# Cross-attention on one core: sums of the exponentials taken by ScalarE, their reciprocals spread by GpSimd and turned by TensorE, in a new order of steps

## The chip, the cores and the metric

One core of one Trainium2 chip runs the whole program: TensorE (PE), VectorE (DVE), ScalarE (ACT), GpSimd (POOL) and the DMA queue of SyncE (SP). The metric is the device time of one execution in microseconds. Before the change it is 1871.25 us, the median of three runs (1869.41 to 1875.81).

## What is computed

Two layers on 32 batches of 64 tokens, 256 wide, each layer with a cross-attention, a mixing stage and a feed-forward stage; all in float32. The change concerns only the two cross-attentions, which read 256 keys a batch. The first has a mask, the second none:

```python
qh = _split_heads(q @ Wq.T + bq)
kh = _split_heads(k @ Wk.T + bk)
vh = _split_heads(v @ Wv.T + bv)
attn = jnp.einsum('bhqc,bhkc->bhqk', qh, kh) * SCALE
attn = jnp.where(mask == 0, -jnp.inf, attn)
attn = jax.nn.softmax(attn, axis=-1)
out = jnp.einsum('bhqk,bhkc->bhqc', attn, vh)
...
x = x + _L0_xattn_ref(_layernorm(x, axis=-1), ctx_1024, ctx_1024, mask_1x1xSxS2_ik0, L0_xattn_Wq, ...)
```

There are 16 heads of 16 channels. The softmax divides by the sum of 256 exponentials, for each head and query.

## The kernel before

The program is six stages one after another: masked cross-attention, delta rule, routed attention, unmasked cross-attention, self-attention with routing, experts. Between stages there is a barrier of all engines. The function `cross_attention` writes both cross-attentions. It goes over 16 tiles of 128 queries (two batches of 64). Each engine runs a fixed list of steps, written out by hand in `CROSS_ORDERS`: in a word such as `K1.2` the letter is the step, the digits its part, and the number behind the point how many tiles it is ahead. The list is repeated once a tile, so several tiles are under way at once. Engines wait for each other by counting semaphores. `stage_turns` numbers those steps of PE that write the one PSUM bank `stage_ps`: each waits until the result before it has been copied out.

The steps of tile u:

- `xn` (DVE) normalises, `x` (PE, L344) transposes, and DVE copies to `xnT` (L494); `Q` (PE, L351) makes queries, ACT adds the bias (L433), POOL spreads them so that each head has its own rows (`spread`, L474) and adds the output bias to the residual (`bo`, L469).
- `K0`, `K1` (PE, L357) make keys, copied out by ACT (L439); `W0`, `W1` (PE, L365) make values, copied out by DVE (L502). Queries, keys and values all go through `stage_ps`.
- `S0`, `S1` (PE, L375), one for each half of the heads, write four score banks; `M` (DVE, L511, masked L516) takes the maxima, `E` (ACT, L449) the exponentials, in two instructions a step, 16 a tile. In the unmasked stage `E` reads the score bank itself, so the next `S` waits for it; in the masked one `M` writes a copy in SBUF.
- `T` (PE, L385), eight a tile with four transposes each, turns the exponentials; `c` copies them out: bank 0 by DVE (L523), bank 1 by ACT (L456).
- `A0` to `A3` (PE, L398) multiply them with the values: 16 products each, which take 32 columns of the array, four at a time. `Z` (PE, L410) multiplies them with ones (`parones`) in the same way, so that each sum of exponentials stands 16 times, once beside each channel that it divides, in the other half of bank `out_ps`.
- `mul` (DVE) takes the reciprocal of all 256 columns (L527) and multiplies (L530), which gives `outT`; `O` (PE, L418) is the output product, again in `stage_ps`; `R` (DVE, L535) adds it to the residual; `stats` (L539) prepares the next normalisation.

The line numbers are those of the kernel before; the changed kernel's are given with the change.

## Time and profile before

| | us |
|---|---|
| median of three runs | 1871.25 |
| the profiled execution | 1878.98 |
| its span, first to last instruction | 1877.2 |
| masked cross-attention, first and last product | 20.1 and 357.0 |
| unmasked cross-attention, first and last product | 1159.8 and 1486.4 |
| one tile in the steady part, masked and unmasked | 19.60 and 19.16 |

The profile is one execution with the hardware's profiler. Busy time is when an engine computes; waiting for semaphores is not in it. Matmuls overlap, so the time that a step of PE takes is read here from its start to the start of the next step, which is shorter than its printed duration. Most float32 products are recorded twice. A granted clock of 1.00 is TensorE's upper level of 2.4 GHz.

### The profile page before, as it was taken

How to read it: one execution, taken by the hardware profiler on the slowest of the kernel's cores; microseconds unless marked ns; L12 is line 12 of the kernel's file. 1: busy time of each engine (PE TensorE's matmuls, PEld its weight loads, DVE VectorE, ACT ScalarE, POOL GpSimd, SP SyncE). 2: the span in 40 equal slices, each digit the busy share in tenths (PEclk: the TensorE clock that was granted, in tenths of full speed). 3: DMA queues.
4: the chain of work that ended last, by engine and by line, in shares of the span. 5: the costliest groups of instructions: out<-in, count | busy, mean ns of one | idle time of the engine just before them, and what ended most of it. 6: DMA issues, size and time to landing. Idle time of an engine off the chain costs nothing. (4 is left out here: it accounts for less than half of the span.)

```text
span 1877.2 us, 43691 instructions
## 1 busy us (share of the span) xinstructions
...
## 2 busy tenths in 40 slices
...
DMA packets 55700, 98.58 MB, mean 53 GB/s; under 512 B 7760, under 2 KB 32720, under 8 KB 55504
## 3 DMA queue, kind: packets, MB, share of 16 engines
...
q14 instruction: 53, 0.43, 0.1%
...
## 5 line engine op out<-in xcount | busy, mean ns | idle before, releaser
L1140 PE MATMUL switch_m_ps<-switch_held_wqkv,switch_xnT 128*128 128x384 f32 x1024 | 362.9, 493 | 0.0
L1140 PEld LDWEIGHTS switch_m_ps<-switch_held_wqkv,switch_xnT 128*128 128x128 f32 x1024 | 190.8, 193 | 137.2 <-issue 47.7
L1299 DVE SCALAR_TENSOR_TENSOR switch_qkv<-switch_m_ps,switch_route,switch_qkv 128x384 f32<-128x384 f32 x240 | 148.3, 618 | 113.5 <-PE switch_m_ps L1140 112.0
L1793 PEld LDWEIGHTS moe_h_ps<-moe_xsT,moe_w 128*128 128x128 f32 x1280 | 151.7, 195 | 2.0
L1793 PE MATMUL moe_h_ps<-moe_xsT,moe_w 128*128 128x128 f32 x1280 | 151.8, 278 | 0.0
L385 PE MATMUL x_turn_ps<-res_ident,x_probs 128*128 128x128 f32 x1024 | 142.8, 275 | 4.5 <-DVE x_probsT L523 2.4
L1803 PE MATMUL moe_y_ps<-moe_held_w,moe_hiddenT 128*128 x640 | 144.6, 379 | 0.0
L1357 DVE SCALAR_TENSOR_TENSOR res_x<-switch_o_ps,switch_route,res_x 128x256 f32<-128x256 f32 x256 | 123.9, 484 | 34.0 <-PE switch_o_ps L1179 26.6
L385 PEld LDWEIGHTS x_turn_ps<-res_ident,x_probs 128*128 128x128 f32 x1024 | 118.1, 141 | 32.3 <-issue 19.7
L357 PE MATMUL x_stage_ps<-x_ctxT,x_weights_wk 128*128 128x512 f32 x256 | 132.6, 643 | 7.7 <-ACT x_queries L433 3.0
L1179 PE MATMUL switch_o_ps<-switch_held_wo,switch_headT 128*128 128x512 f32 x256 | 130.6, 604 | 0.6 <-ACT switch_headT L1218 0.4
L365 PE MATMUL x_stage_ps<-x_weights_wv,x_ctxT 128*128 128x256 f32 x512 | 128.1, 394 | 3.3 <-DVE x_values L502 1.7
L1803 PEld LDWEIGHTS moe_y_ps<-moe_held_w,moe_hiddenT 128*128 128x128 f32 x640 | 118.6, 190 | 14.5
L474 POOL TENSOR_TENSOR x_qspread<-x_queries,x_weights_parscale 128x256 f32<-128x256 f32 x64 | 37.9, 613 | 535.4 <-ACT x_queries L433 535.4
L1826 ACT ACTIVATE moe_hiddenT<-moe_h_ps 128x512 f32<-128x512 f32 x80 | 47.8, 597 | 245.5 <-PE moe_h_ps L1793 245.5
L456 ACT ACTIVATE x_probsT<-x_turn_ps 128x512 f32<-128x512 f32 x128 | 76.4, 597 | 137.0 <-PE x_turn_ps L385 136.9
L502 DVE TENSOR_TENSOR x_values<-x_stage_ps,x_weights_bv 128x256 f32<-128x256 f32 x128 | 48.4, 420 | 115.9 <-PE x_stage_ps L365 115.9
L449 ACT ACTIVATE x_probs<-x_score_ps,x_negpeak 128x256 f32<-128x256 f32 x256 | 102.4, 498 | 28.5 <-DVE x_negpeak L511 28.4
L365 PEld LDWEIGHTS x_stage_ps<-x_weights_wv,x_ctxT 128*128 128x128 f32 x512 | 94.3, 194 | 22.7 <-ACT x_keysT L439 4.7
L449 ACT ACTIVATE x_probs<-x_masked,x_negpeak 128x256 f32<-128x256 f32 x256 | 108.4, 502 | 0.0
L516 DVE CUSTOM_DVE_ANT_0 x_masked<-x_score_ps,x_unmask 128x256 f32<-128x256 f32 x256 | 92.8, 419 | 13.6 <-PE x_score_ps L375 13.6
L523 DVE COPY x_probsT<-x_turn_ps 128x512 f32<-128x512 f32 x128 | 87.8, 686 | 18.9 <-PE x_turn_ps L385 18.9
...
## 6 DMA issues: line engine op xcount, KB each, us to landing
...
moe_xs<-rows,moe_held_source POOLq DMA_INDIRECT x40, 5.3
```

The costliest lines, as they stand in the source:

```text
L357: mm = nc.tensor.matmul(stage_ps[:, :], wk[:, k, n * P:(n + 1) * P], ctxT[p][:, k, :], start=k == 0, stop=k == KC - 1)
L365: mm = nc.tensor.matmul(stage_ps[:, i * DIM:(i + 1) * DIM], ctxT[p][:, k, at:at + P], wv[:, k, :], start=k == 0, stop=k == KC - 1)
L385: mm = nc.tensor.transpose(turn_ps[j][:, at:at + P], probs[n // BPT][:, 2 * j + i, n % BPT, k * P:(k + 1) * P], res.ident[:])
L449: ins = nc.scalar.activation(probs[n][:, j, b, :], scores, ACT.Exp, bias=negpeak[n][:, j, b:b + 1], scale=1.0 if mask is None else -1.0)
L516: ins = nc.vector.tensor_tensor_reduce(masked[n][:, j, b, :], score_ps[j][:, b * KEYS:(b + 1) * KEYS], unmask[:, :], 1.0, HUGE, ALU.add, A ...
L523: nc.vector.tensor_copy(probsT[:, n, 0:2, :, :].rearrange("p r k q -> p (r k q)"), turn_ps[0][:, :]).then_inc(s.turned[0], 1)
L1140: mm = nc.tensor.matmul(m_ps[e % M_BANKS][:, 0:3 * FFN_HEAD], xnT[:, u, k, :], wqkv[:, e, k, :], start=k == 0, stop=k == KC - 1)
L1179: nc.tensor.matmul(o_ps[n % O_BANKS][:, :], headT[:, :], wo[:, O_PER * n:O_PER * (n + 1), :].rearrange("p e c -> p (e c)"), start=True, st ...
L1299: ins = nc.vector.scalar_tensor_tensor(qkv[u % 2][:, :], product, weight, qkv[u % 2][:, :], ALU.mult, ALU.add)
L1357: nc.vector.scalar_tensor_tensor(row(res.x, t), o_ps[n % O_BANKS][:, i * DIM:(i + 1) * DIM], route[:, t, e:e + 1], row(res.x, t), ALU.mult ...
L1793: mm = nc.tensor.matmul(h_ps[n][:, f * P:(f + 1) * P], w1[j % EXPERT_WEIGHTS][:, k, at:at + P], xsT[j % 2][:, k, :], start=k == 0, stop=k ...
L1803: mm = nc.tensor.matmul(y_ps[j % 2][:, 0:DIM], hiddenT[j % 2][:, f, :], res.w2[:, bass.ds(e * FC + f, 1), :].rearrange("p a d -> p (a d)") ...
```

## The change

Each exponential also gives the sum over its 256 keys (`accum_out`), so 16 columns of `total` a tile. `I0` and `I1` (DVE, L545) take reciprocals of these sums alone, 128x8 for each half of the heads. `L0` and `L1` (POOL, L474) multiply each with a pattern of ones and zeros (`rowhead`), which repeats it over the channels of its head and clears the others: `share`. `Z` (PE, L409) is now four products of `share` with `fold` (two 64x64 identities, one above the other), which turn it and write 256 columns of `stage_ps`; so `Z` is an eighth step in that bank's turns. `D` (ACT, L456) copies it out to `scales`, and `mul` (DVE, L540) multiplies with that. All lists of steps are new. Other lines of the changed kernel: x L347, Q L354, K L360, W L368, S L378, T L388, A L401, O L416 on PE; Q L431, K L437, E L448, c L460 on ACT; W L513 on DVE.

```diff
     True: {
         "tensor": (
-            "T30.0 Q.2 T31.0 A1.0 A2.0 A3.0 Z.0 K0.2 S1.1 O.0 T00.1 K1.2 T01.1 T10.1 W0.2 A0.1 T11.1 W1.2 "
-            "T20.1 S0.2 x.3 T21.1").split(),
+            "T30.0 T31.0 x.2 A2.0 Q.2 A1.0 A3.0 K0.2 S1.1 O.0 T00.1 T01.1 K1.2 T10.1 T11.1 W0.2 S0.2 "
+            "T20.1 W1.2 A0.1 T21.1 Z.1").split(),
...
         "pool": (
-            "spread.4 bo.4").split(),
+            "L1.2 spread.4 bo.4 L0.3").split(),
...
     False: {
         "tensor": (
-            "T31.0 Q.2 A2.0 A1.0 Z.0 A3.0 K0.2 S1.1 O.0 T01.1 T00.1 K1.2 T11.1 T10.1 W0.2 A0.1 T20.1 W1.2 "
-            "T21.1 S0.2 x.3 T30.1").split(),
+            "T11.0 W0.1 A0.0 T20.0 W1.1 S0.1 T21.0 x.2 A1.0 Q.2 A2.0 T30.0 Z.0 T31.0 K0.2 A3.0 T00.1 K1.2 "
+            "S1.1 T01.1 O.0 T10.1").split(),
...
         "pool": (
-            "bo.3 spread.4").split(),
+            "L0.4 spread.5 L1.4 bo.5").split(),
...
-        self.sources["parscale"], self.sources["parones"] = a[f"parscale{layer}"], a["parones"]
+        self.sources["parscale"], self.sources["rowhead"] = a[f"parscale{layer}"], a["rowhead"]
+        self.sources["fold"] = a["small_ident"]
...
-        turns = stage_turns(orders["tensor"], ("x", "Q", "K", "W", "O"))
+        turns = stage_turns(orders["tensor"], ("x", "Q", "K", "W", "Z", "O"))
...
-        inverse, outT = st.sb("inverse", [P, DIM]), st.sb("outT", [P, KC, P])
+        total, inverse = ([st.sb(f"{n}{i}", [P, PAIRS, BPT]) for i in range(KC)] for n in ("total", "inverse"))
+        share, outT = [st.sb(f"share{i}", [P, BPT, PAIRS, STRIP]) for i in range(KC)], st.sb("outT", [P, KC, P])
+        scales = st.sb("scales", [P, DIM])
...
                     elif what == "Z":
-                        for i in range(2):
-                            pe.wait_ge(s.turned[i], GROUPS * (u + 1))
-                        after(pe, s.outT, u)
-                        for i in range(4):
-                            e, k = i // 2, i % 2
-                            for r in range(PAIRS):
-                                mm = nc.tensor.matmul(
-                                    out_ps[r * STRIP:(r + 1) * STRIP, DIM:].rearrange("p (g q) -> p g q", q=SEQ),
-                                    parones[:, e, :], probsT[:, :, r, k, e * SEQ:(e + 1) * SEQ],
-                                    start=i == 0, stop=i == 3)
-                        mm.then_inc(s.summed, 1)
+                        pe.wait_ge(s.share, KC * (u + 1))
+                        for g in range(GROUPS):
+                            mm = nc.tensor.matmul(stage_ps[:, g * SEQ:(g + 1) * SEQ],
+                                                  share[g // BPT][:, g % BPT, :, :].rearrange("p r c -> p (r c)"), fold[:, :],
+                                                  start=True, stop=True)
+                        mm.then_inc(s.full, 1)
...
                     elif what == "E":
                         act.wait_ge(s.peak, PAIRS * (KC * u + n) + j + 1)
                         after(act, s.turn[j // 2], GROUPS * (u - 1) + BPT * (n + 1))
+                        after(act, s.inverse, KC * (u - 1) + n + 1)
                         for b in range(BPT):
...
-                                                       scale=1.0 if mask is None else -1.0)
+                                                       scale=1.0 if mask is None else -1.0,
+                                                       accum_out=total[n][:, j, b:b + 1])
                         ins.then_inc(s.exp, 1)
+                    elif what == "D":
+                        act.wait_ge(s.full, turns["Z", u] + 1)
+                        after(act, s.outT, u)
+                        nc.scalar.activation(scales[:, :], stage_ps[:, 0:DIM], ACT.Copy).then_inc(s.free, 1)
...
-                    if what == "bo":
+                    if what == "L":
+                        pool.wait_ge(s.inverse, KC * u + n + 1)
+                        after(pool, s.full, turns["Z", u - 1] + 1 if u else 0)
+                        nc.gpsimd.tensor_tensor(share[n][:, :, :, :].rearrange("p b r c -> p r b c"),
+                                                inverse[n][:, :, :].unsqueeze(3).to_broadcast([P, PAIRS, BPT, STRIP]),
+                                                rowhead[:, :].unsqueeze(1).unsqueeze(1).to_broadcast(
+                                                    [P, PAIRS, BPT, STRIP]), ALU.mult).then_inc(s.share, 1)
+                    elif what == "bo":
...
                     elif what == "mul":
-                        dve.wait_ge(s.summed, SUMMED * (u + 1))
-                        nc.vector.reciprocal(inverse[:, :], out_ps[:, DIM:]).then_inc(s.inverse, 1)
-                        dve.wait_ge(s.inverse, u + 1)
+                        dve.wait_ge(s.summed, GROUPS * (u + 1))
+                        dve.wait_ge(s.free, turns["Z", u] + 1)
                         after(dve, s.full, turns["O", u - 1] + 1 if u else 0)
-                        nc.vector.tensor_tensor(whole(outT[:, :, :]), out_ps[:, 0:DIM], inverse[:, :],
+                        nc.vector.tensor_tensor(whole(outT[:, :, :]), out_ps[:, 0:DIM], scales[:, :],
                                                 ALU.mult).then_inc(s.outT, 1)
+                    elif what == "I":
+                        dve.wait_ge(s.exp, PAIRS * (KC * u + n + 1))
+                        after(dve, s.share, KC * (u - 1) + n + 1)
+                        nc.vector.reciprocal(inverse[n][:, :, :], total[n][:, :, :]).then_inc(s.inverse, 1)
...
-              "parones": ones_of, "block_mask": block_mask,
+              "rowhead": c[:, None] // SEQ == (np.arange(STRIP) // HEAD)[None, :], "block_mask": block_mask,
```

TensorE, one period of the masked stage, the first full one, before (`x_turn_ps` is T, `x_out_ps` A or Z, `x_score_ps` S, and `x_stage_ps` the shared bank, with the step told by what is read):

```order
L344 MATMUL x_stage_ps<-res_ident,x_xn 128x128 x2
L385 MATMUL x_turn_ps<-res_ident,x_probs 128x128 x8
L351 MATMUL x_stage_ps<-x_xnT,x_weights_wq 128x128 x4
L385 MATMUL x_turn_ps<-res_ident,x_probs 128x128 x4
L398 MATMUL x_out_ps<-x_probsT,x_values 32x64 x48
L410 MATMUL x_out_ps<-x_probsT,x_weights_parones 32x256 x16
L357 MATMUL x_stage_ps<-x_ctxT,x_weights_wk 128x512 x2
L375 MATMUL x_score_ps<-x_keysT,x_qspread 128x256 x8
L418 MATMUL x_stage_ps<-x_weights_wo,x_outT 128x256 x2
L385 MATMUL x_turn_ps<-res_ident,x_probs 128x128 x4
L357 MATMUL x_stage_ps<-x_ctxT,x_weights_wk 128x512 x2
L385 MATMUL x_turn_ps<-res_ident,x_probs 128x128 x8
```

And after:

```order
L409 MATMUL x_stage_ps<-x_weights_fold,x_share 128x64 x4
L388 MATMUL x_turn_ps<-res_ident,x_probs 128x128 x8
L347 MATMUL x_stage_ps<-res_ident,x_xn 128x128 x2
L401 MATMUL x_out_ps<-x_probsT,x_values 32x64 x16
L354 MATMUL x_stage_ps<-x_xnT,x_weights_wq 128x128 x4
L401 MATMUL x_out_ps<-x_probsT,x_values 32x64 x32
L360 MATMUL x_stage_ps<-x_ctxT,x_weights_wk 128x512 x2
L378 MATMUL x_score_ps<-x_keysT,x_qspread 128x256 x8
L416 MATMUL x_stage_ps<-x_weights_wo,x_outT 128x256 x2
L388 MATMUL x_turn_ps<-res_ident,x_probs 128x128 x8
L360 MATMUL x_stage_ps<-x_ctxT,x_weights_wk 128x512 x2
L388 MATMUL x_turn_ps<-res_ident,x_probs 128x128 x8
```

The transposes of a tile stand in pairs, Z has become whole-width and stands ahead of the last two T, and x has gone from before two T to before a single A.

TensorE in the unmasked stage, before, from x of one tile to W of the next:

```order
L344 MATMUL x_stage_ps<-res_ident,x_xn 128x128 x2
L385 MATMUL x_turn_ps<-res_ident,x_probs 128x128 x8
L351 MATMUL x_stage_ps<-x_xnT,x_weights_wq 128x128 x4
L398 MATMUL x_out_ps<-x_probsT,x_values 32x64 x32
L410 MATMUL x_out_ps<-x_probsT,x_weights_parones 32x256 x16
L398 MATMUL x_out_ps<-x_probsT,x_values 32x64 x16
L357 MATMUL x_stage_ps<-x_ctxT,x_weights_wk 128x512 x2
L375 MATMUL x_score_ps<-x_keysT,x_qspread 128x256 x8
L418 MATMUL x_stage_ps<-x_weights_wo,x_outT 128x256 x2
L385 MATMUL x_turn_ps<-res_ident,x_probs 128x128 x8
L357 MATMUL x_stage_ps<-x_ctxT,x_weights_wk 128x512 x2
L385 MATMUL x_turn_ps<-res_ident,x_probs 128x128 x8
```

And after:

```order
L347 MATMUL x_stage_ps<-res_ident,x_xn 128x128 x2
L401 MATMUL x_out_ps<-x_probsT,x_values 32x64 x16
L354 MATMUL x_stage_ps<-x_xnT,x_weights_wq 128x128 x4
L401 MATMUL x_out_ps<-x_probsT,x_values 32x64 x16
L388 MATMUL x_turn_ps<-res_ident,x_probs 128x128 x4
L409 MATMUL x_stage_ps<-x_weights_fold,x_share 128x64 x4
L388 MATMUL x_turn_ps<-res_ident,x_probs 128x128 x4
L360 MATMUL x_stage_ps<-x_ctxT,x_weights_wk 128x512 x2
L401 MATMUL x_out_ps<-x_probsT,x_values 32x64 x16
L388 MATMUL x_turn_ps<-res_ident,x_probs 128x128 x4
L360 MATMUL x_stage_ps<-x_ctxT,x_weights_wk 128x512 x2
L378 MATMUL x_score_ps<-x_keysT,x_qspread 128x256 x8
```

A1, A2 and A3 stood together around Z; now each stands alone, x and Q have one A between them, and the new Z stands between two single T with K behind.

ScalarE in the masked stage after the change (`x_total` are the sums, `x_scales` the copy D):

```order
L460 ACTIVATE x_probsT<-x_turn_ps 128x512
L448 ACTIVATE x_probs,x_total<-x_masked,x_negpeak 128x256 x2
L460 ACTIVATE x_probsT<-x_turn_ps 128x512
L456 ACTIVATE x_scales<-x_stage_ps 128x256
L460 ACTIVATE x_probsT<-x_turn_ps 128x512
L448 ACTIVATE x_probs,x_total<-x_masked,x_negpeak 128x256 x2
L431 ACTIVATE x_queries<-x_stage_ps,x_weights_bq 128x128 x2
L448 ACTIVATE x_probs,x_total<-x_masked,x_negpeak 128x256 x2
```

D stands between the copies c21 and c31, with one exponential step and the copy of the queries behind them.

## Rows read from the trace of the kernel before

**Rows 1.** Windows, one period of each stage: from:to, length, busy PE, PEld, DVE, ACT, POOL.
```profile
200.57:220.17 19.60, 19.45 (x278) 13.97 (x269) 13.22 (x47) 10.51 (x25) 1.87 (x4) 1.00 0.10 29
1251.03:1270.19 19.16, 19.16 (x264) 14.02 (x263) 12.65 (x22) 10.01 (x24) 1.88 (x3) 1.00 0.11 30
```

**Rows 2.** Windows, from K0 of tile 15 to the end of each stage.
```profile
320.22:357.00 36.78, 30.10 (x472) 21.26 (x468) 23.14 (x70) 16.76 (x37) 0.00 (x0) 1.00 0.01 2
...
1451.44:1486.50 35.06, 29.58 (x474) 21.39 (x468) 22.52 (x35) 14.90 (x35) 0.00 (x0) 1.00 0.12 42
```

**Rows 3.** Timeline of PE, masked: start, length, what, records. Z and K.
```profile
200.57 1.93 PE L410 MATMUL x_out_ps<-x_probsT,x_weights_parones 128*32 128x256 f32 x32
202.43 1.98 PE L357 MATMUL x_stage_ps<-x_ctxT,x_weights_wk 128*128 128x512 f32 x4
```

**Rows 4.** Timeline of PE, unmasked, from x to the T before W1.
```profile
1254.36 0.44 PE L344 MATMUL x_stage_ps<-res_ident,x_xn 128*128 128x128 f32 x2
1254.63 1.04 PE L385 MATMUL x_turn_ps<-res_ident,x_probs 128*128 128x128 f32 x8
1255.51 1.06 PE L351 MATMUL x_stage_ps<-x_xnT,x_weights_wq 128*128 128x128 f32 x8
1256.49 1.10 PE L398 MATMUL x_out_ps<-x_probsT,x_values 128*32 128x64 f32 x64
1257.41 1.91 PE L410 MATMUL x_out_ps<-x_probsT,x_weights_parones 128*32 128x256 f32 x32
1259.14 0.63 PE L398 MATMUL x_out_ps<-x_probsT,x_values 128*32 128x64 f32 x32
1259.70 1.98 PE L357 MATMUL x_stage_ps<-x_ctxT,x_weights_wk 128*128 128x512 f32 x4
1261.61 1.15 PE L375 MATMUL x_score_ps<-x_keysT,x_qspread 32*128 32x256 f32 x16
1262.69 1.13 PE L418 MATMUL x_stage_ps<-x_weights_wo,x_outT 128*128 128x256 f32 x4
1263.66 1.04 PE L385 MATMUL x_turn_ps<-res_ident,x_probs 128*128 128x128 f32 x8
1264.53 1.88 PE L357 MATMUL x_stage_ps<-x_ctxT,x_weights_wk 128*128 128x512 f32 x4
1266.25 1.04 PE L385 MATMUL x_turn_ps<-res_ident,x_probs 128*128 128x128 f32 x8
1267.19 1.99 PE L365 MATMUL x_stage_ps<-x_weights_wv,x_ctxT 128*128 128x256 f32 x8
1269.11 0.65 PE L398 MATMUL x_out_ps<-x_probsT,x_values 128*32 128x64 f32 x32
1269.70 0.66 PE L385 MATMUL x_turn_ps<-res_ident,x_probs 128*128 128x128 f32 x4
```

**Rows 5.** Timeline of the weight loads, self-attention stage.
```profile
1515.02 0.97 PEld L1510 LDWEIGHTS self_logit_ps<-moe_held_gate,self_normedT 128*128 128x128 f32 x8
```

**Rows 6.** Timeline of the weight loads, masked: those of K1 behind O and T.
```profile
207.13 0.30 PEld L357 LDWEIGHTS x_stage_ps<-x_ctxT,x_weights_wk 128*128 128x128 f32 x2 [0.39 <-DVE res_x L535]
```

**Rows 7.** Timeline of ACT, masked: six exponentials.
```profile
200.30 2.50 ACT L449 ACTIVATE x_probs<-x_masked,x_negpeak 128x256 f32<-128x256 f32 x6
```

**Rows 8.** Timeline of ACT, self-attention: an exponential's sum is read, the next exponential.
```profile
1498.02 0.19 ACT L1551 ACTIVATION_READ_ACCUMULATOR self_probs<-self_score_ps,self_negpeak 128x1 f32 x1
1498.11 0.30 ACT L1551 ACTIVATE self_probs<-self_score_ps,self_negpeak 128x64 f32<-128x64 f32 x1
```

**Rows 9.** Timeline of DVE, unmasked: the copy of x.
```profile
1254.84 0.42 DVE L494 COPY x_xnT<-x_stage_ps 128x256 f32<-128x256 f32 x1 [1.12 <-PE x_stage_ps L344]
```

**Rows 10.** Groups of instructions: busy us and mean ns, idle before.
```profile
L527 DVE RECIPROCAL x_inverse<-x_out_ps 128x256 f32<-128x256 f32 x32 | 56.2, 1758 | 51.7 <-PE x_out_ps L398 26.4 <-PE x_out_ps L410 25.3
```

**Rows 11.** Timeline of PE, masked: O of the last tile.
```profile
355.92 1.10 PE L418 MATMUL x_stage_ps<-x_weights_wo,x_outT 128*128 128x256 f32 x4 [2.42 <-DVE x_outT L530]
```

More of the change, by code:

```diff
@@ L188 @@
 LOWEST = -HUGE
-SUMMED = GROUPS + 1
 CROSS_ORDERS = {
@@ L194 @@
         "tensor": (
-            "T30.0 Q.2 T31.0 A1.0 A2.0 A3.0 Z.0 K0.2 S1.1 O.0 T00.1 K1.2 T01.1 T10.1 W0.2 A0.1 T11.1 W1.2 "
-            "T20.1 S0.2 x.3 T21.1").split(),
+            "T30.0 T31.0 x.2 A2.0 Q.2 A1.0 A3.0 K0.2 S1.1 O.0 T00.1 T01.1 K1.2 T10.1 T11.1 W0.2 S0.2 "
+            "T20.1 W1.2 A0.1 T21.1 Z.1").split(),
         "scalar": (
-            "K1.1 c01.0 E10.0 E11.0 c11.0 E12.0 E13.0 c21.0 c31.0 Q.2 E00.1 E01.1 E02.1 K0.2 E03.1").split(),
+            "E02.3 K0.4 E03.3 E10.3 c01.3 K1.4 E11.3 E12.3 E13.3 c11.3 E00.4 c21.3 D.3 c31.3 E01.4 Q.5").split(),
         "vector": (
-            "M02.2 M03.2 stats.0 mul.1 M10.2 R.1 c00.2 M11.2 M12.2 M13.2 W0.3 xn.4 c10.2 W1.3 c20.2 x.4 "
-            "M00.3 c30.2 M01.3").split(),
+            "c20.-3 W1.-2 M01.-2 x.-1 M02.-2 c30.-3 xn.0 M03.-2 mul.-3 M10.-2 R.-3 M11.-2 c00.-2 M12.-2 "
+            "I0.-2 M13.-2 c10.-2 W0.-1 stats.-3 M00.-1 I1.-2").split(),
         "pool": (
-            "spread.4 bo.4").split(),
+            "L1.2 spread.4 bo.4 L0.3").split(),
     },
@@ L206 @@
         "tensor": (
-            "T31.0 Q.2 A2.0 A1.0 Z.0 A3.0 K0.2 S1.1 O.0 T01.1 T00.1 K1.2 T11.1 T10.1 W0.2 A0.1 T20.1 W1.2 "
-            "T21.1 S0.2 x.3 T30.1").split(),
+            "T11.0 W0.1 A0.0 T20.0 W1.1 S0.1 T21.0 x.2 A1.0 Q.2 A2.0 T30.0 Z.0 T31.0 K0.2 A3.0 T00.1 K1.2 "
+            "S1.1 T01.1 O.0 T10.1").split(),
         "scalar": (
-            "E00.-1 Q.0 E01.-1 E02.-1 E03.-1 K0.0 E10.-1 c01.-1 K1.0 E11.-1 c11.-1 E12.-1 E13.-1 c21.-1 "
-            "c31.-1").split(),
+            "E12.0 E13.0 c11.0 c21.0 E00.1 Q.2 E01.1 D.0 c31.0 E02.1 K0.2 E03.1 K1.2 c01.1 E10.1 E11.1").split(),
         "vector": (
-            "M02.1 M03.1 mul.0 stats.-1 M10.1 R.0 M11.1 M12.1 c00.1 M13.1 c10.1 W0.2 c20.1 xn.3 W1.2 x.3 "
-            "M00.2 c30.1 M01.2").split(),
+            "I1.1 stats.0 W1.2 M00.2 x.3 M01.2 c30.1 M02.2 M03.2 I0.2 mul.1 c00.2 M10.2 M11.2 R.1 c10.2 "
+            "M12.2 M13.2 W0.3 xn.4 c20.2").split(),
         "pool": (
-            "bo.3 spread.4").split(),
+            "L0.4 spread.5 L1.4 bo.5").split(),
     },
@@ L314, in cross_attention @@
         s.turn, s.turned = ([st.sem(f"{n}{j}") for j in range(2)] for n in ("turn_full", "turned"))
[L315 removed]
+        s.summed, s.inverse, s.share, s.outT, s.stats = (st.sem(n) for n in ("summed", "inverse", "share", "outT_ready",
+                                                                             "stats"))
         s.scored = s.exp if mask is None else s.peak
@@ L464, in _, with step @@
             def _(pool):
-                def step(what, u):
+                def step(what, u, n=0):
                     p = u % 2
-                    if what == "bo":
+                    if what == "L":
[6 more added lines that the diff above has]
+                    elif what == "bo":
                         pool.wait_ge(s.xn, u + 1)
```

17 lines of the change are left out of this document (8 added, 9 removed).

## The prediction

> **What bounds the kernel now.** The change touches only the two cross-attentions (from 20 to 358 us and from 1158 to 1487 us), so I read their own stretches rather than the page's averages over six stages. The busy time by window shows one period of each, one tile of 128 queries: masked 19.60 us with PE busy 19.45, DVE 13.2, ACT 10.5, POOL 1.9; unmasked 19.16 us with PE busy all of it; clock 1.00 in both, its upper level [rows 1]. So PE is the bound, and a period is the sum of PE's steps plus a little waiting. There are 13 such periods from K0 of tile 2 to K0 of tile 15. What then follows, with no next tile to fill the waits, takes 36.8 and 35.1 us, of which PE is busy only 30.1 and 29.6 [rows 2].
>
> In the timelines of PE I read what a step occupies: from its start to that of the next. The row sums (Z) occupy 1.86 us in the masked stage [rows 3] and 1.73 in the other [rows 4]. And the same K occupies 1.91 us before score products (1259.70 to 1261.61) but 1.72 before transposes (1264.53 to 1266.25) [rows 4]. So passing from products of whole width to the narrow ones of S, A and the old Z costs about 0.19 us. Leaving them costs more: an A, with a quarter of Z's columns (1.73/4 = 0.43), occupies 0.56 to 0.59 before K or T. A narrow run costs about 0.32 us beside its work.
>
> **The change, part by part.**
>
> PE's sums: 16 narrow products of 256 columns go. Four of whole width with 64 moving columns come, each in two passes, so eight weight loads. No row has this shape; the nearest is L1510, whole-width weights with 8 moving columns, eight loads in 0.97 us [rows 5]. Two loads take 0.30 [rows 6], so they stand (0.97-0.30)/6 = 0.11 apart. 64 columns take less than that a pass: 16 products, four at a time, in 1.73 us give 0.43 per 256 columns, so 0.11 for 64 in both passes. I take the loads, 8 x 0.11 = 0.88 us; the ends are 0.44 (columns alone) and 1.1 (0.88 and a switch). Saved by the replacement alone: 0.98 us a tile masked, 0.85 unmasked.
>
> ACT: 16 exponentials a tile also give sums. Now six take 2.50 us, one lasting 0.5, so they stand 0.40 apart [rows 7]. Where the kernel already adds up so, the read of the accumulator lasts 0.19 us, but the next exponential starts 0.09 after the read does [rows 8]. That is 16 x 0.09 = 1.4 us; if nothing overlapped, 0.69 for each instead of 0.40, 16 x 0.29 = 4.6. Plus a copy of 128x256 from PSUM (D), 0.4 us like DVE's of that size [rows 9]. ACT goes from 10.5 to 12.3 us a period, at worst 15.5: under PE's, off the path unless a chain of exponentials comes late (below).
>
> DVE: the reciprocal of 128x256 goes, 1.76 us a tile [rows 10]; two of 128x8 come, each between 1.76/32 = 0.05 and the 0.42 of a 256-wide copy [rows 9]; I take 0.1. In a steady period this is worth nothing to PE, since K and S covered the old one. At a stage's end nothing did: O waited 2.42 us for outT [rows 11].
>
> POOL: two spreads a tile of 256 elements. Its three instructions a period now take 1.9 us, 0.6 each [rows 1]; so 1.2 us more, at most twice that if repeated operands are read slower. They follow I0 and I1, which wait for the exponentials E03 and E13. By steps of 0.5 us L1 is over 1.8 us before Z masked and 5 us before it unmasked. Behind L0 on POOL waits the spreading of the queries, which S needs half a period later; behind I0 on DVE, unmasked, wait mul, c00 and M10, and E03 is over 1 us before S1 wants its score banks. Nothing on the path.
>
> The stage's one PSUM bank now serves eight steps a tile, not seven. Z holds it for product (0.88+0.19), copy (0.4) and two handovers (0.05 each), 1.55 us from its start. And x, which had two T behind it, now has one A before Q. It lasts 0.44 us (1254.36), DVE's copy 0.42 from 0.04 later [rows 4, 9]; with the handover Q can start 0.98 after x, and x and A occupy 0.31+0.57. New wait: 0.1. Masked, two T and x follow Z (0.88+0.88 > 1.55): none. Unmasked, only T31 stands between Z and K0 (0.88+0.46 = 1.34): 0.2 to 0.3.
>
> Order, masked. K1's wait for R (0.39 us of idle weight loader [rows 6]) ends, since two T stand behind O. The new period by steps, each as in [rows 4] before the like neighbour: two T 0.87, x 0.31, A 0.57, Q 0.98, two A 1.00, K 1.91, S 1.08, O 0.97, two T 0.87, K 1.72, two T 0.94, W 1.92, S 1.08, T 0.49, W 1.92, A 0.59, T 0.50, Z 0.88: 18.6, with the wait of x 18.7. That is -0.9 a tile.
> Order, unmasked. A is cut into four runs and the old Z no longer joins two of them: four narrow runs become six (+0.64); three more single T (0.49 to 0.53 instead of half of 0.87: +0.1 to 0.2); waits 0.1+0.25. Sum: -0.85 + 0.64 + 0.1 + 0.35 = +0.24; I take +0.2, a period of 19.4. This stage gains nothing.
>
> The Trainium skill has a rule against such an order: in TensorEngine Tiling (Array Packing), Tiling Modes, "Changing tiling mode (not just tile) drains the TensorE". The trace agrees, by the 0.19 us above. Were it not so, the unmasked period would gain 0.4, and the whole would come to about 1846 us.
>
> **Ends of the stages.** Masked: two Z less 1.0 each; O's wait for outT goes, as only the product with the scales is left between A3 and O; against that the last exponentials take longer and c31 stands behind D. I take -5.5 of 36.8 us (-3 to -7) [rows 2, 11]. Unmasked: S1 of the last tile comes to wait for exponentials that stand behind D and c31 (1.7 us), T21 for c11 behind E13; that eats nearly all: -0.7 (-3 to +1). Heads: K0 of tile 2 comes one masked gain earlier, -0.9; unmasked 0. The one more DMA of constants lies beside loads that end before the first product.
>
> **Sum.** Masked -0.9 - 13 x 0.9 - 5.5 = -18.1; unmasked 13 x 0.2 - 0.7 = +1.9; together -16.2 us. The profiled execution took 1878.98 us, 1.8 of it around its span, 7.7 above the median of the three runs; the difference is set against the median: 1871.25 - 16.2 = 1855.
>
> **Rivals.**
> *Both stages gain* (0.2). If Z goes down to the columns' 0.44 us and the waits of 0.1 and 0.25 don't come, the unmasked stage gains 0.5 a tile instead of losing 0.2: 13 x 0.7 = 9, and the masked 3 more: 1843. For it: DVE and ACT are idle for a third of each period [rows 1]. Against it: loads 0.11 apart [rows 5].
> *Late handovers of the one bank* (0.2). Its emptiers also make the exponentials (now 1.0 us a pair) and the maxima. A wait of 0.4 us a tile beyond the forecast, 32 x 0.4 = 13, gives 1868, within 0.3% of no change. For it: x, and Z unmasked, have one short step as cover. Against it: of the seven steps now only K1 waits [rows 1, 6].
> *Slower: the exponentials become the chain* (0.07). Unmasked, the exponential reads the scores' PSUM itself, so S0 waits for E13, which follows S1 by M10 and eight exponentials (E10 to E13). At 0.09 extra each this leaves 1.8 us, 0.22 for each; beyond 0.31 every 0.1 costs 0.8 us a tile. At 0.6 extra it is 2.3 us there and about 0.8 masked: 16 x 3.1 = 50, less the 16: 1905. Against it: reads 0.09 apart, and 0.29 even without overlap [rows 8].
>
> **How the numbers follow.** The forecast has 0.53, with its own range of 1849 to 1862 (Z 0.1 either way is 3 us, the ends 3, and the next stage's start falls where the clock goes between its two levels, a few us either way). For 8 in 10 the range reaches to the first rival and the second: 1843 to 1868. A measurement of this kernel tells about 0.3% (5.6 us) from no change. Faster by more: 0.53 + 0.2 + 0.09 of the second = 0.82; within: 0.1; slower: 0.08.
>
> **What the next profile would show.** Right: four products L409 in 0.9 us from start to start; masked periods of 18.6 to 18.8, unmasked of 19.3 to 19.5 with PE idle before K0 behind the copy L456; exponentials 0.5 apart; the last O no longer 2.4 us behind outT. Wrong: an unmasked period under 19.0 or over 19.8, a masked one over 19.2 (late handovers: PE waits for L431, L437 or L513), or S waiting for L448.

## The result and the profile after

The changed kernel takes 1853.97 us, the median of four runs (1851.46 to 1858.64); the kernel before, on the same chip, 1873.53 (1869.41 to 1877.36). The ratio is 0.990 [0.987, 0.993], a gain of 19.6 us, where 16.2 were forecast. In a repeat the ratio was 0.988 [0.986, 0.990]. The profiled execution took 1851.46 us, its span is 1849.6, which is 27.6 us less than the one before.

Where these 27.6 us lie, read from the timelines of PE by the starts of the steps:

| us | before | after | forecast |
|---|---|---|---|
| masked, first x to last O | 335.86 | 313.49 | -18.1 |
| of it first x to K0 of tile 2 | 42.93 | 40.10 | -0.9 |
| of it 13 periods to K0 of tile 15 | 257.24 | 242.92 | -11.7 |
| one steady period | 19.60 | 18.68 | 18.7 |
| of it K0 of tile 15 to the last O | 35.69 | 30.47 | -5.5 |
| unmasked, first x to last O | 325.55 | 324.35 | +1.9 |
| of it first x to K0 of tile 2 | 42.41 | 42.54 | 0 |
| of it 13 periods to K0 of tile 15 | 249.24 | 247.45 | +2.6 |
| one steady period | 19.17 | 19.00 | 19.4 |
| of it K0 of tile 15 to the last O | 33.90 | 34.36 | -0.7 |
| the rest, which the change doesn't touch | 1215.8 | 1211.8 | 0 |

The last line is no effect of the change: from the first product of the delta rule to the unmasked stage's first x it is 798.2 us before and 795.9 after, and in the twelve profiles of this study, whichever kernel, 795.7 to 798.9. Some 4 of the 27.6 us are such differences between executions. They are one reason why the medians show less than the profiles; another is that the profiled execution before lay 7.7 us above its median and the one after was the fastest of its four.

One period of each stage, windows of the profile after (from:to, length, busy PE, PEld, DVE, ACT, POOL, granted clock), which answer to [rows 1]:

```profile
182.00:200.68 18.68, 18.66 (x246) 13.84 (x242) 11.65 (x49) 12.71 (x42) 3.10 (x5) 1.00 0.11 30
1240.00:1259.00 19.00, 18.94 (x246) 13.71 (x242) 11.19 (x23) 12.07 (x42) 3.05 (x6) 1.00 0.10 29
```

PE is still busy nearly all the time. ACT rose to 12.7 and 12.1 us (12.3 forecast), DVE fell by 1.5, POOL rose by the two spreads.

Timeline of PE after, unmasked, one period from Z to Z (start, length, what), which answers to [rows 4]:

```profile
1233.14 1.00 PE L409 MATMUL x_stage_ps<-x_weights_fold,x_share 128*128 128x64 f32 x8
1233.98 0.61 PE L388 MATMUL x_turn_ps<-res_ident,x_probs 128*128 128x128 f32 x4
1234.62 1.98 PE L360 MATMUL x_stage_ps<-x_ctxT,x_weights_wk 128*128 128x512 f32 x4
1236.53 0.65 PE L401 MATMUL x_out_ps<-x_probsT,x_values 128*32 128x64 f32 x32
...
1237.61 1.88 PE L360 MATMUL x_stage_ps<-x_ctxT,x_weights_wk 128*128 128x512 f32 x4
1239.42 1.15 PE L378 MATMUL x_score_ps<-x_keysT,x_qspread 32*128 32x256 f32 x16
...
1240.99 1.03 PE L416 MATMUL x_stage_ps<-x_weights_wo,x_outT 128*128 128x256 f32 x4
1241.86 1.04 PE L388 MATMUL x_turn_ps<-res_ident,x_probs 128*128 128x128 f32 x8
1242.73 1.89 PE L368 MATMUL x_stage_ps<-x_weights_wv,x_ctxT 128*128 128x256 f32 x8
1244.55 0.65 PE L401 MATMUL x_out_ps<-x_probsT,x_values 128*32 128x64 f32 x32
...
1249.02 0.38 PE L347 MATMUL x_stage_ps<-res_ident,x_xn 128*128 128x128 f32 x2
1249.33 0.65 PE L401 MATMUL x_out_ps<-x_probsT,x_values 128*32 128x64 f32 x32
1250.01 1.13 PE L354 MATMUL x_stage_ps<-x_xnT,x_weights_wq 128*128 128x128 f32 x8
...
1252.15 1.00 PE L409 MATMUL x_stage_ps<-x_weights_fold,x_share 128*128 128x64 f32 x8
```

The new Z occupies 0.84 us (0.88 forecast). A before Q occupies 0.68 instead of 0.58, the forecast wait of 0.1 behind x. T before K0 occupies 0.64, where one of two T that stand together takes 0.44 [rows 4]: a wait of 0.20 for D, as forecast. There are six narrow runs, four A and two S, each on its own, and six T that stand alone instead of two.

The chain of exponentials, timeline of ACT after, unmasked:

```profile
1242.13 0.48 ACT L448 ACTIVATE x_probs<-x_score_ps,x_negpeak 128x256 f32<-128x256 f32 x1
1242.49 0.21 ACT L448 ACTIVATION_READ_ACCUMULATOR x_probs<-x_score_ps,x_negpeak 128x1 f32 x1
1242.58 0.48 ACT L448 ACTIVATE x_probs<-x_score_ps,x_negpeak 128x256 f32<-128x256 f32 x1
```

One exponential starts 0.45 us after the other, and 0.09 after the read does, as in [rows 8].

### The profile page after: what moved, and what is told of

It is laid out like the page before. It is cut to its first block and busy times, and to the rows that moved or that the text cites. A ratio compares the mean times of both kernels' runs of the same rounds, so it can differ in the third digit from the quotient of the medians.

```text
span 1849.6 us, 42949 instructions
## 1 busy us (share of the span) xinstructions
PE 1701.4 (92%) x16848; PEld 1274.9 (69%) x16848; DVE 968.9 (52%) x2757; ACT 626.0 (34%) x1882; POOL 347.1 (19%) x426
## 5 line engine op out<-in xcount | busy, mean ns | idle before, releaser
L388 PE MATMUL x_turn_ps<-res_ident,x_probs 128*128 128x128 f32 x1024 | 151.6, 281 | 5.2 <-ACT x_probsT L460 2.4
L388 PEld LDWEIGHTS x_turn_ps<-res_ident,x_probs 128*128 128x128 f32 x1024 | 115.1, 144 | 39.4 <-issue 20.5
L360 PE MATMUL x_stage_ps<-x_ctxT,x_weights_wk 128*128 128x512 f32 x256 | 131.1, 636 | 5.3 <-ACT x_queries L431 3.0
L448 ACT ACTIVATE x_probs<-x_masked,x_negpeak 128x256 f32<-128x256 f32 x256 | 126.7, 498 | 16.7 <-DVE x_negpeak L527 16.6
L368 PE MATMUL x_stage_ps<-x_weights_wv,x_ctxT 128*128 128x256 f32 x512 | 124.8, 387 | 2.4 <-ACT x_keysT L437 1.6
L448 ACT ACTIVATE x_probs<-x_score_ps,x_negpeak 128x256 f32<-128x256 f32 x256 | 118.1, 475 | 10.3 <-DVE x_negpeak L522 10.3
L527 DVE CUSTOM_DVE_ANT_0 x_masked<-x_score_ps,x_unmask 128x256 f32<-128x256 f32 x256 | 96.8, 416 | 40.9 <-PE x_score_ps L378 40.7
L474 POOL TENSOR_TENSOR x_share<-x_inverse,x_weights_rowhead 128x256 f32<-128x256 f32 x64 | 39.5, 617 | 415.1 <-DVE x_inverse L545 415.1
L460 ACT ACTIVATE x_probsT<-x_turn_ps 128x512 f32<-128x512 f32 x128 | 76.4, 597 | 97.1 <-PE x_turn_ps L388 96.2
L368 PEld LDWEIGHTS x_stage_ps<-x_weights_wv,x_ctxT 128*128 128x128 f32 x512 | 93.3, 192 | 19.0 <-ACT x_keysT L437 4.7
L492 POOL MEMSET x_values<- 128x2048 f32 x4 | 7.2, 1820 | 506.8 <-POOLq L45 506.8
```

The lines of the kernel that those rows point to most:

```text
L360: mm = nc.tensor.matmul(stage_ps[:, :], wk[:, k, n * P:(n + 1) * P], ctxT[p][:, k, :], start=k == 0, stop=k == KC - 1)
L368: mm = nc.tensor.matmul(stage_ps[:, i * DIM:(i + 1) * DIM], ctxT[p][:, k, at:at + P], wv[:, k, :], start=k == 0, stop=k == KC - 1)
L388: mm = nc.tensor.transpose(turn_ps[j][:, at:at + P], probs[n // BPT][:, 2 * j + i, n % BPT, k * P:(k + 1) * P], res.ident[:])
L448: ins = nc.scalar.activation(probs[n][:, j, b, :], scores, ACT.Exp, bias=negpeak[n][:, j, b:b + 1], scale=1.0 if mask is None else -1.0, a ...
L527: ins = nc.vector.tensor_tensor_reduce(masked[n][:, j, b, :], score_ps[j][:, b * KEYS:(b + 1) * KEYS], unmask[:, :], 1.0, HUGE, ALU.add, A ...
```

## Experiments

Each is compared with the steady periods of the kernel that it was made from: 19.60 masked and 19.17 unmasked before, 18.68 and 19.00 after. These agree between the two profiles of the changed kernel to 0.01 us, so one profile tells a few hundredths. Experiments 1 to 8 are single executions, so nothing rests here on their total times.

**1. Is PE's time for the row sums worth its full length?** The kernel before with a quarter of the sum products; the reciprocal reads a tile of ones, so the division by the sums is left out.

```diff
-                        for i in range(4):
+                        for i in range(1):
...
-                                    start=i == 0, stop=i == 3)
+                                    start=True, stop=True)
...
-                        nc.vector.reciprocal(inverse[:, :], out_ps[:, DIM:]).then_inc(s.inverse, 1)
+                        nc.vector.reciprocal(inverse[:, :], plain[:, :]).then_inc(s.inverse, 1)
```

> The kernel before, with only the first 4 of the 16 products of the row sums and the reciprocal taken of a tile of ones (the division is left out). If TensorE is the bound of a steady period, three quarters of Z go at full value: masked 1.86 to about 0.5, a period of 18.3 us instead of 19.62; unmasked 17.9 instead of 19.17, less what a shorter cover of the queries' copy gives back (up to 0.2). Rival, that a period is set by the chain over the vector and scalar engines: the periods stay within 0.3 us of 19.6 and 19.2.

Periods 18.30 and 17.87, both 1.30 us shorter; 1831.88 us against 1875.56. Timeline of PE, unmasked:

```profile
1264.77 0.61 PE L411 MATMUL x_out_ps<-x_probsT,x_weights_parones 128*32 128x256 f32 x8
1265.20 0.63 PE L399 MATMUL x_out_ps<-x_probsT,x_values 128*32 128x64 f32 x32
```

This Z occupies 0.43 us instead of 1.73, and the whole 1.30 us shows in the period: what PE is spared here in a steady tile, the kernel gains.

**2. The new sums in the old orders.** The changed kernel with the lists of steps of before, the new steps put in where they fit.

```diff
-            "T30.0 T31.0 x.2 A2.0 Q.2 A1.0 A3.0 K0.2 S1.1 O.0 T00.1 T01.1 K1.2 T10.1 T11.1 W0.2 S0.2 "
-            "T20.1 W1.2 A0.1 T21.1 Z.1").split(),
+            "T30.0 Q.2 T31.0 A1.0 A2.0 A3.0 Z.0 K0.2 S1.1 O.0 T00.1 K1.2 T01.1 T10.1 W0.2 A0.1 T11.1 W1.2 T20.1 S0.2 x.3 T21.1").split(),
...
-            "T11.0 W0.1 A0.0 T20.0 W1.1 S0.1 T21.0 x.2 A1.0 Q.2 A2.0 T30.0 Z.0 T31.0 K0.2 A3.0 T00.1 K1.2 "
-            "S1.1 T01.1 O.0 T10.1").split(),
+            "T31.0 Q.2 A2.0 A1.0 Z.0 A3.0 K0.2 S1.1 O.0 T01.1 T00.1 K1.2 T11.1 T10.1 W0.2 A0.1 T20.1 W1.2 T21.1 S0.2 x.3 T30.1").split(),
```

> The changed kernel with the steps in the old orders, Z in its old place, and D, I and L put in between. Theory: the new Z alone gives 0.9 to 1.0 us a tile; in the masked order no step stands between it and K0, so K0 waits for the copy D, about 0.7 us: 19.3 to 19.5 us a period. In the unmasked one A3 stands between and there are four narrow runs plus one instead of six: 18.6 to 18.8, below the 18.98 of the new order. Rival, that the new orders bring the unmasked gain: over 19.1 there.

Periods 19.44 and 18.87; 1868.51 us. Timeline of PE, masked:

```profile
215.79 1.10 PE L405 MATMUL x_stage_ps<-x_weights_fold,x_share 128*128 128x64 f32 x8
217.36 1.98 PE L356 MATMUL x_stage_ps<-x_ctxT,x_weights_wk 128*128 128x512 f32 x4 [0.47 <-ACT x_scales L452]
```

Masked, K0 directly behind Z waits for the bank until D has copied it out, so Z occupies 1.57 us, and the gain is only 0.16 us a tile; the new order makes the other 0.76. Unmasked it is the other way round: the old order takes 0.13 us less than the new one, although it has a wait of its own (0.37 us at Z, behind the copy of Q), for which the expectation of 18.6 to 18.8 was too low. The new order's two more narrow runs and its lone T are dearer than the wait that it avoids.

**3. The price of a narrow run.** The changed kernel with four products of 32x64 more, in the masked stage alone between two transposes, in the unmasked one behind A0, where a narrow run stands already.

```diff
+                    elif what == "N":
+                        for r in range(PAIRS):
+                            nc.tensor.matmul(out_ps[r * STRIP:(r + 1) * STRIP, DIM:DIM + SEQ], fold[:, 0:STRIP], fold[:, :],
+                                             start=True, stop=True)
...
-O.0 T00.1 T01.1 K1.2
+O.0 T00.1 N.1 T01.1 K1.2
...
-W0.1 A0.0 T20.0
+W0.1 A0.0 N.0 T20.0
```

> The changed kernel with four more narrow products a tile (constants times constants, into the unused half of the bank; their result isn't read), 0.11 us of columns: in the masked stage alone between two transposes T00 and T01, in the unmasked one directly behind A0. The difference of what the two stages lose is the price of a narrow run of its own. As predicted before the change (0.32 and 0.1 for parting the transposes): masked +0.5, unmasked +0.1. By the slots of the changed kernel (1.82 against 1.72 in, 0.58 against 0.43 out, so 0.25 and 0.1): masked +0.45. If changing the shape were free: both +0.1 to +0.2.

Masked 19.08 (+0.40, where 0.45 to 0.5 was expected), unmasked 19.12 (+0.12). Timeline of PE, masked:

```profile
198.08 0.60 PE L384 MATMUL x_turn_ps<-res_ident,x_probs 128*128 128x128 f32 x4
198.61 0.32 PE L404 MATMUL x_out_ps<-x_weights_fold 128*32 128x64 f32 x8
198.86 0.66 PE L384 MATMUL x_turn_ps<-res_ident,x_probs 128*128 128x128 f32 x4
199.36 1.88 PE L356 MATMUL x_stage_ps<-x_ctxT,x_weights_wk 128*128 128x512 f32 x4
```

Joined to another narrow run the four products cost what their columns take, 0.11 us (a quarter of Z's 0.43 for 256 columns). Alone, T, N and T occupy 0.53 + 0.25 + 0.50 where two T took 0.88: 0.40, so 0.29 beside the columns. That is the price of one more narrow run, the parting of the two T included.

**4. Is the slower Q a wait?** Unmasked, x one step earlier, so that T21 stands behind it.

```diff
-S0.1 T21.0 x.2 A1.0 Q.2
+S0.1 x.2 T21.0 A1.0 Q.2
```

> The changed kernel with x ahead of T21 instead of behind it in the unmasked stage, so that T21 and A1 stand between x and Q. If the wait of Q for the copy of x costs its 0.1 us and, as the slots suggest, another 0.08 of a slower start behind a wait (Q 1.06 instead of 0.98), the unmasked period falls by 0.15 to 0.2, from 18.98 to 18.8; if the slower start is only a matter of what follows, by 0.1. The masked stage is unchanged at 18.67.

Unmasked 18.94, 0.06 less. Timeline of PE:

```profile
1247.12 0.65 PE L397 MATMUL x_out_ps<-x_probsT,x_values 128*32 128x64 f32 x32
1247.70 1.16 PE L350 MATMUL x_stage_ps<-x_xnT,x_weights_wq 128*128 128x128 f32 x8
1248.79 0.65 PE L397 MATMUL x_out_ps<-x_probsT,x_values 128*32 128x64 f32 x32
```

The wait of 0.10 is gone (A occupies 0.58), but Q occupies 1.09, against 1.06 with the wait and 0.98 behind transposes [rows 4]. So the slow Q is no wait: it comes of standing behind a narrow run. That Q and the order of x and T21 give a little back is why the period fell by 0.06 only.

**5. What the sums cost the exponentials.** No `accum_out`; the totals are set to one once, so the division by the sums is left out.

```diff
-                                                       scale=1.0 if mask is None else -1.0,
-                                                       accum_out=total[n][:, j, b:b + 1])
+                                                       scale=1.0 if mask is None else -1.0)
```

> The changed kernel with plain exponentials; the sums are set to one once, so the division is left out. Price of the sums on ScalarE. Theory (they are off TensorE's path): the periods stay at 18.68 and 19.00 us to 0.02; ScalarE's busy time a period falls by what the reads take; only the ends of the stages, where O and T wait for the last exponentials, are shorter, by 0.5 to 1.5 us each. Rival, that the sums hold up the tiles: the unmasked period falls by 0.1 or more.

Periods 18.68 and 19.00, unchanged. A window of one unmasked period, and in the timeline of PE the masked end:

```profile
1248.03:1267.04 19.01, 18.95 (x241) 13.71 (x239) 11.20 (x23) 10.60 (x27) 3.05 (x5) 1.00 0.11 30
```

```profile
324.31 1.06 PE L388 MATMUL x_turn_ps<-res_ident,x_probs 128*128 128x128 f32 x8 [1.09 <-DVE x_probsT L533]
```

ACT is busy 10.6 us instead of 12.1, and PE doesn't notice. The expected half to one and a half us at the stage ends did not come (30.5 and 34.8 us). Masked, PE waits there for DVE's copies, in the changed kernel by the same 1.09 us. Unmasked the end can't be read: the waits were shorter (S1 0.26 us instead of 0.63, the longest 1.95 instead of 2.06), but from 1450 us to the stage's end the granted clock was 0.50, longer than in the changed kernel.

**6. More exponentials.** The changed kernel with one exponential more in each step E, eight a tile, into a spare tile.

```diff
+                        nc.scalar.activation(spare[:, n, j, :], masked[n][:, j, 0, :] if mask is not None else
+                                             score_ps[j][:, 0:KEYS], ACT.Exp, bias=negpeak[n][:, j, 0:1],
+                                             scale=1.0 if mask is None else -1.0)
```

> The changed kernel with one more exponential of 128x256 in each step E, into a tile that nobody reads: 8 more a tile, 3.0 to 3.4 us of ScalarE, as if each of the 16 took 0.2 us more. It tests the slack that the prediction gave the chain of exponentials (0.22 us for each of eight in the unmasked stage, some 1.7 us): unmasked 19.0 to 19.2 us, since the four more in the chain from S1 to S0 take 1.5; masked 18.7 to 18.9. If the slack were not there: unmasked 20 us and more, with S waiting for the exponentials.

Periods 18.68 and 19.01, again unchanged. A window of one unmasked period:

```profile
1244.64:1263.65 19.01, 18.95 (x240) 13.71 (x239) 11.29 (x23) 14.86 (x51) 3.05 (x5) 1.00 0.10 29
```

ACT may be busy 14.9 of 19.0 us without a further wait of PE: the chain that the third rival feared carries four more exponentials at 0.36, 1.4 us of the 1.8 that were forecast as slack. The extra time lies in the ends, 34.8 and 37.6 us (4.3 and 3.2 longer), and in the masked start. Part of it is the clock: it was granted at 0.50 from 335 to 340 us and from 1467 us to the end of the unmasked stage.

**7. What sets the new Z's time.** Z with 128 moving columns in the masked stage and 16 in the other, of another matrix, so what it writes is no longer the reciprocals in place.

```diff
-                            mm = nc.tensor.matmul(stage_ps[:, g * SEQ:(g + 1) * SEQ],
-                                                  share[g // BPT][:, g % BPT, :, :].rearrange("p r c -> p (r c)"), fold[:, :],
+                            wide = P if mask is not None else 16
+                            mm = nc.tensor.matmul(stage_ps[:, g * wide:(g + 1) * wide],
+                                                  share[g // BPT][:, g % BPT, :, :].rearrange("p r c -> p (r c)"), res.ident[:, 0:wide],
```

> The changed kernel with other moving columns in the four products of Z, the columns of an identity: 128 in the masked stage, 16 in the unmasked one (the scales are then wrong, the times of all else are not touched). If the loading of the weights sets the time of Z, as predicted (8 loads 0.11 apart), both stay at 0.84 us to 0.05. If the columns did, the masked Z would double (1.7) and the unmasked one fall to a quarter (0.2 to 0.3).

Timelines of PE, masked and unmasked:

```profile
165.80 1.06 PE L410 MATMUL x_stage_ps<-res_ident,x_share 128*128 128x128 f32 x8
166.69 1.04 PE L388 MATMUL x_turn_ps<-res_ident,x_probs 128*128 128x128 f32 x8
...
1231.34 0.96 PE L410 MATMUL x_stage_ps<-res_ident,x_share 128*128 128x16 f32 x8
1232.15 0.64 PE L388 MATMUL x_turn_ps<-res_ident,x_probs 128*128 128x128 f32 x4
```

Z occupies 0.81 us with 16 columns, 0.84 with 64 and 0.89 with 128. So not the columns set it but the eight weight loads, about 0.105 each, as [rows 5] had it; the first rival, in which the columns alone counted, is refuted.

**8. DVE's reciprocal alone.** The kernel before with the reciprocal of 8 columns instead of 256; the others keep a one, so most of the division is left out.

```diff
-                        nc.vector.reciprocal(inverse[:, :], out_ps[:, DIM:]).then_inc(s.inverse, 1)
-                        dve.wait_ge(s.inverse, u + 1)
+                        nc.vector.reciprocal(inverse[:, 0:8], out_ps[:, DIM:DIM + 8]).then_inc(s.inverse, 1)
+                        dve.wait_ge(s.inverse, u + 2)
```

> The kernel before with the reciprocal taken of 8 columns instead of 256 (the others stay one, so most of the division is left out): 1.76 us less a tile on VectorE, nothing else. Theory: nothing in a steady period (19.60 and 19.17 stay), all of it at the ends, where O waits for outT: 1.34 + 2.42 us masked, 0.80 + 2.43 unmasked become about 0 + 0.7 each, so the ends are 2.5 to 3.1 us shorter. Rival, that the reciprocal is part of what the change saved in each tile: periods fall.

Periods 19.60 and 19.17, unchanged; the ends 32.8 and 31.5 us, 2.9 and 2.4 shorter. So of the 5.2 us that the change took off the masked end, the reciprocal alone can make 2.9. Timeline of PE, masked, the last O, beside [rows 11]:

```profile
350.48 1.10 PE L418 MATMUL x_stage_ps<-x_weights_wo,x_outT 128*128 128x256 f32 x4 [0.87 <-DVE x_outT L530]
```

The reciprocal is off the path in every steady tile and on it once or twice at a stage's end.

**9. An order with five narrow runs.** From experiments 2 to 4: the changed kernel with another unmasked order, close to the new masked one, on all four engines (PE's is shown). A1 and A3 stand together, O and K0 as in the old order, and T30 and T31 behind Z hide the bank's handover.

```diff
-            "T11.0 W0.1 A0.0 T20.0 W1.1 S0.1 T21.0 x.2 A1.0 Q.2 A2.0 T30.0 Z.0 T31.0 K0.2 A3.0 T00.1 K1.2 "
-            "S1.1 T01.1 O.0 T10.1").split(),
+            "T30.0 T31.0 x.2 A2.0 Q.2 A1.0 A3.0 K0.2 S1.1 O.0 T00.1 T01.1 K1.2 T10.1 T11.1 W0.2 A0.1 T20.1 W1.2 T21.1 S0.2 Z.1").split(),
```

> The changed kernel with another order for the unmasked stage: on TensorE T30 T31 x A2 Q A1 A3 K0 S1 O T00 T01 K1 T10 T11 W0 A0 T20 W1 T21 S0 Z, so five narrow runs instead of six, transposes in pairs, and two T behind Z; D ahead of the first exponential on ScalarE. By the slots of the runs so far (Q 1.06, two A 1.03, K 1.91, S 1.08, O 0.97, two T 0.87, K 1.72, two T 0.94, W 1.92, A 0.58, T 0.49, W 1.72, T 0.53, S 1.08, Z 0.84, two T 0.87, x 0.31, A 0.68): 18.6 us instead of 19.0, unless S1 waits for E03. 13 periods of 0.4 are 5 us, so 1849 us, if the stage's ends are alike. If narrow runs and order don't matter, 19.0 and 1854 us as the changed kernel.

Unmasked 18.73, 0.27 less than the changed kernel, masked 18.68. The median of five runs is 1845.48 us (1843.84 to 1849.96), the ratio to the kernel before 0.984 [0.983, 0.986]. This version beats both kernels, the changed one by 8.1 us in the medians of the same chip; the profiles account for 4.8 of that, the unmasked stage with 319.53 us instead of 324.36. Timeline of PE, unmasked, and the start of the next tile's Z:

```profile
1252.21 1.10 PE L405 MATMUL x_stage_ps<-x_weights_fold,x_share 128*128 128x64 f32 x8
1253.15 1.04 PE L384 MATMUL x_turn_ps<-res_ident,x_probs 128*128 128x128 f32 x8
...
1270.94 1.11 PE L405 MATMUL x_stage_ps<-x_weights_fold,x_share 128*128 128x64 f32 x8
```

Z pays 0.10 for standing behind the narrow S0: it occupies 0.94. That is most of what the period lies above the 18.6 that was expected.

**10. The changed kernel again,** on the chip of experiment 9.

> The changed kernel itself on the same chip, for the comparison with the other order and for how far the stages that the change does not touch differ from one profiled execution to the next. Periods of 18.68 and 19.00 us as before; the time from the first product behind the masked stage to the first of the unmasked one within 2 us of the 795.9 of the first profile; 1854 us in the median.

1853.59 us (1849.08 to 1854.67, four runs) against 1875.40, the ratio 0.988 [0.986, 0.990]; periods 18.68 and 19.00, the unmasked end 34.36 as in the first profile. The stages between took 798.1 us, just outside the 2 us expected. The masked end was 29.2 us against 30.5: in the first profile a stretch of it ran at the lower level, as this window shows (last but two: the granted clock):

```profile
326.00:328.00 2.00, 1.69 (x32) 1.39 (x36) 1.27 (x4) 1.40 (x5) 0.62 (x1) 0.52 0.00 0
```

## Why the prediction was right, and where its steps were not

**The masked stage** came out as forecast: Z 0.84 (0.88), the period 18.68 (18.7), the end 5.2 us shorter (5.5), the last O waits 0.63 us for outT instead of 2.42. The whole stage gained 22.4 us in the profiles, not 18.1. The 13 periods of the kernel before took 2.4 us more than 13 times 19.60, in short pauses in three of them (two of the three returned in experiment 8), and its start was 2.8 us longer, not 0.9: W0 of the first tile took 3.71 us at 33.27, after the change 1.99, although the windows there show a granted clock of 1.00 in both profiles. Experiment 2 shows that both parts were needed: without the new order the handover behind Z takes back most of what Z gives.

**The unmasked stage** was forecast to lose 0.2 us a tile and gained 0.17; times 13 that is 5 us, the main error. The step that failed most is "four narrow runs become six (+0.64); three more single T [...] (+0.1 to 0.2)". The groups of steps, before and after, by their starts, means of the steady tiles:

| us a tile | before | after | change |
|---|---|---|---|
| Z | 1.73 | 0.84 | -0.89 |
| four A (0.10 of it now the wait for x's copy) | 2.07 | 2.43 | +0.36 |
| eight T (0.20 of it now the wait for D, before 0.07 a wait ahead of W0) | 3.71 | 3.98 | +0.27 |
| K0, K1 | 3.63 | 3.72 | +0.09 |
| W0, W1 | 3.65 | 3.65 | 0 |
| O | 0.97 | 0.87 | -0.10 |
| Q, x, two S | 3.41 | 3.52 | +0.11 |

By these groups Z gave 0.04 more than forecast. Of waits, 0.10 and 0.20 came, and 0.10 in K0, which starts late behind a wait (below). But W0 of the kernel before had a wait ahead of it too, 0.07 in its two T (0.94 instead of 0.87) and 0.10 in W0, and that one went; the prediction had read only K1 as waiting. The sum is 0.23, where 0.35 stood. The rest, 0.89 - 0.23 - 0.16 = 0.50, is what the two more narrow runs do, where 0.64 + 0.1 stood. That is 0.24 of the 0.40 us by which the period was missed, and the waits are 0.12 of it. The reason shows in the weight loads. Timelines of PE's weight loads, the kernel before, K0 behind A and K1 behind transposes, whose products start at 1259.70 and 1264.53 [rows 4]:

```profile
1259.70 0.30 PEld L357 LDWEIGHTS x_stage_ps<-x_ctxT,x_weights_wk 128*128 128x128 f32 x2
...
1264.42 0.30 PEld L357 LDWEIGHTS x_stage_ps<-x_ctxT,x_weights_wk 128*128 128x128 f32 x2
```

The same, the changed kernel, the weights of K0 behind its wait, of O and of W0, whose products start at 1234.62, 1240.99 and 1242.73:

```profile
1234.61 0.30 PEld L360 LDWEIGHTS x_stage_ps<-x_ctxT,x_weights_wk 128*128 128x128 f32 x2 [0.27 <-ACT x_scales L456]
...
1240.88 0.73 PEld L416 LDWEIGHTS x_stage_ps<-x_weights_wo,x_outT 128*128 128x128 f32 x4
...
1242.62 1.60 PEld L368 LDWEIGHTS x_stage_ps<-x_weights_wv,x_ctxT 128*128 128x128 f32 x8
```

Behind transposes, without a wait, the weights are loaded 0.11 us before the first product, beside the last one of the step before. Behind a narrow run they are loaded only when it has ended, and the product starts late. The same goes for a step behind a wait, as K0 above and W0 of the kernel before:

```profile
1267.19 1.59 PEld L365 LDWEIGHTS x_stage_ps<-x_weights_wv,x_ctxT 128*128 128x128 f32 x8
```

So the "0.19 us" of passing into a narrow run, read from a K between two narrow runs, is a sum: about 0.10 for what stands before K and 0.10 for what stands behind it. K behind transposes occupies 1.82 before a narrow step and 1.72 before others. The price list that the steps show is 0.10 into a narrow run, 0.13 out of it (A occupies 0.58 alone, 0.46 when another narrow step follows), and on the step behind it 0.10 if its products are of whole width (0.07 at Q behind its wait), 0.06 if it is a transpose. A run between transposes then costs 0.29, as in experiment 3. That is near to the 0.32 of the prediction, but with the parting of the T in it, which I counted once more (0.1). I also miscounted the single T: there are four more, not three, and by the list the narrow runs beside them are all that makes them dearer. And I missed what the order gives: O no longer stands behind S1 and occupies 0.87 instead of 0.97. By this list two more runs make 2 x 0.23 = 0.46; the steps behind the six runs now, five T and Q, cost 0.37, those behind the four before, K0, O, T and x, 0.32. That is 0.51, beside the 0.50 measured. In the masked stage, where the prediction took each step from a like neighbour, the errors nearly cancelled: W1 took 0.09 less than put down, Q 0.07 more.

That late weight loads are the cause of what the step behind a run costs is read from their times and was not tested by itself; the prices do not depend on it.

The Trainium skill (TensorEngine Tiling (Array Packing), Tiling Modes) says that a change of mode drains the engine. The trace agrees in that a run alone costs 0.29 us beside its columns (experiment 3); but the forecast that the stage loses by it was wrong, since Z's gain of 0.89 is more than the 0.50 of the runs and the 0.23 of the waits.

**The unmasked end** was forecast 0.7 us shorter and became 0.5 longer. The waits came where they were forecast, S1 behind the exponentials (0.63) and T21 for c11 behind E13 (2.06). Timeline of PE after:

```profile
1445.37 1.15 PE L378 MATMUL x_score_ps<-x_keysT,x_qspread 32*128 32x256 f32 x16 [0.63 <-ACT x_probs L448]
...
1452.33 0.94 PE L388 MATMUL x_turn_ps<-res_ident,x_probs 128*128 128x128 f32 x4 [2.06 <-ACT x_probsT L460]
1453.21 1.94 PE L401 MATMUL x_out_ps<-x_probsT,x_values 128*32 128x64 f32 x64
1455.07 1.04 PE L388 MATMUL x_turn_ps<-res_ident,x_probs 128*128 128x128 f32 x4
1455.95 1.00 PE L409 MATMUL x_stage_ps<-x_weights_fold,x_share 128*128 128x64 f32 x8
```

What I missed is what follows the wait. Windows of the same stretch:

```profile
1450.00:1452.00 2.00, 0.28 (x3) 0.04 (x1) 1.27 (x4) 2.00 (x9) 0.00 (x0) 1.00 0.00 0
1452.00:1454.00 2.00, 1.67 (x36) 1.37 (x37) 0.23 (x1) 0.79 (x2) 0.61 (x1) 0.62 0.00 0
1454.00:1456.00 2.00, 2.00 (x49) 1.83 (x42) 0.00 (x0) 0.00 (x0) 0.00 (x0) 0.52 0.03 8
1456.00:1460.50 4.50, 3.14 (x49) 2.36 (x48) 1.11 (x2) 0.98 (x2) 0.00 (x0) 1.00 0.00 0
```

After PE had stood still for 2.06 us the granted clock was 0.62 and then 0.52, for the most part the lower level of 1.2 GHz, until about 1456. T, two A and T occupy 3.62 us there and 0.49 + 1.03 + 0.50 at the upper level: 1.6 us, more than the 1.2 us by which this term was missed. The repeat shows the same pause and the same stretch. The price is not a fixed one: in experiments 4 and 7, behind the same wait, the granted clock stayed at 0.50 to the stage's end, and the end took 35.7 and 35.8 us instead of 34.4. And in the kernel before the pause of 2.43 us ahead of the last O cost no clock within the stage, which was granted at 1.00 throughout [rows 2]. What decides it, no run here was made to show.

**The rest.** ACT's busy time (12.3 forecast, 12.1 and 12.7) and its distance from the path (experiments 5 and 6), DVE's reciprocal (experiment 8) and the missing wait of K1 were right. "Late handovers" did not come: beyond the two forecast waits only W0 of the masked stage waits, 0.07 us as before. The total was 3 us off in the first comparison and 6 in the repeat; most of it is the unmasked period. Open is what makes executions of one kernel differ by some us outside the steady periods, such as the 1.8 us between the two profiles of the changed kernel from the first masked x to K0 of tile 2, where K1 of the first tile took 3.78 us in one and 1.98 in the other; no run was made for that.
